# Post-norm transformer block: value weights and x's first piece loaded first, two value tiles ahead of M

## What was changed

Piece 0 of x^T and the value weights are issued ahead of the two loads of wqk. The value bias no longer comes as a 128-row block behind the value weights: one row of it is loaded through ScalarE's queue and spread over the partitions by a product with ones. The 256 value columns of tiles 0 and 1 are computed behind the warm-up, ahead of M; their two score columns follow behind M by separate products of 2 columns. Value tiles 2 and 3 move ahead of the g units. The split of the value weights moves from ScalarE to VectorE, that of x's second piece behind M's, and within a g unit the products with xt_lo come last. There are 9 warm-up products in place of 6.

```diff
-            xt_high(0)
-            act.wait_ge(wv_loaded, 16)
-            nc.scalar.activation(wv_hi[:, :, 0:D], wv_raw, ACT.Copy).then_inc(wv_hi_set, 1)
-            xt_high(1)
+            act.dma_start(bv_row[:], v_row).then_inc(bv_loaded, 16)
+            xt_high(0)
...
             act.wait_ge(wb_lo_set, 1)
             for k in range(DC):
                 nc.scalar.activation(m_hi[:, k, :], ps_m[:, k, 0:D], ACT.Copy, scale=SCALE).then_inc(m_hi_set, 1)
+            xt_high(1)
             xt_high(2)
...
+            load_piece(0)
+            sp.dma_start(wv_raw[:], w_v).then_inc(wv_loaded, 16)
             for f in range(DC):
                 sp.dma_start(wqk[:, f, :], w_qk[f, :, :]).then_inc(wqk_loaded[f], 16)
-            load_piece(0)
-            sp.dma_start(wv_in[:, 0:DC * D + D], w_v).then_inc(wv_loaded, 16)
...
                 pe.wait_ge(const_set, 1)
-                for n in range(WARM_UP):
-                    products(psum[:, 7, 0:P], [(ones[:], ones[:])])
+                keep_busy(WARM_UP)
+                for j in range(EARLY):
+                    value_columns(j, 0, D)
...
                 last.then_inc(m_psum, 1)
+                pe.wait_ge(bv_loaded, 16)
+                products(ps_bv, [(ones[0:1, :], bv_row[:])]).then_inc(bv_psum, 1)
...
+            def value_columns(j, a, b):
+                rows_j, some, bias_part = slice(j * P, (j + 1) * P), slice(a, b), b > D
+                pe.wait_ge(xt_hi_set, pieces_for((j + 1) * P))
+                pe.wait_ge(wv_hi_set, 1)
+                if bias_part:
+                    pe.wait_ge(wb_hi_set, 1)
+                products(ps_v[j][:, some], [(xt_hi[:, k, rows_j], wv_hi[:, k, some]) for k in range(DC)], stop=False)
+                pe.wait_ge(xt_lo_set, pieces_for((j + 1) * P))
+                products(ps_v[j][:, some], [(xt_lo[:, k, rows_j], wv_hi[:, k, some]) for k in range(DC)],
+                         start=False, stop=False)
+                pe.wait_ge(wv_lo_set, 1)
+                if bias_part:
+                    pe.wait_ge(wb_lo_set, 1)
+                last = products(ps_v[j][:, some], [(xt_hi[:, k, rows_j], wv_lo[:, k, some]) for k in range(DC)],
+                                start=False)
...
-                products(ps_v[j], [t for k in range(DC) for t in split_terms(
-                    xt_hi[:, k, rows_j], xt_lo[:, k, rows_j], wv_hi[:, k, :], wv_lo[:, k, :])]).then_inc(v_psum, 1)
+                value_columns(j, D if j < EARLY else 0, DV)
...
-            values(0); values(1)
+            for j in range(TPH):
+                values(j)
             g_unit(0); g_unit(1)
-            values(2); values(3)
             scores(0)
...
+                dve.wait_ge(wv_loaded, 16)
+                nc.vector.tensor_copy(wv_hi[:, :, 0:D], wv_raw[:]).then_inc(wv_hi_set, 1)
+                xt_low(0)
+                dve.wait_ge(wv_hi_set, 1)
+                nc.vector.tensor_tensor(wv_lo[:, :, 0:D], wv_raw[:], wv_hi[:, :, 0:D].bitcast(F32),
+                                        ALU.subtract).then_inc(wv_lo_set, 1)
...
-                xt_low(1)
+                dve.wait_ge(bv_psum, 1)
+                nc.vector.tensor_copy(v_bias[:, 0:D], ps_bv).then_inc(bv_set, 1)
                 for k in range(DC):
                     dve.wait_ge(m_hi_set, k + 1)
...
+                xt_low(1)
...
-WARM_UP = 6
+WARM_UP = 9
+EARLY = 2
```

More of the change, by code:

```diff
@@ L19, with postln_block_kernel @@
 W1, W2 = 0, 1
-def postln_block_kernel(nc, x, x_t, w_qk, w_v, cols, w1_t, w2_t, out):
+def postln_block_kernel(nc, x, x_t, w_qk, w_v, v_row, cols, w1_t, w2_t, out):
     S, D = x.shape
@@ L54, in postln_block_kernel @@
         b1_col, identity, b2_row = column[:, 0:FC], column[:, FC:FC + P], column[:, FC + P:]
-        wv_in = sb("wv_in", [P, DC * D + DV])
-        wv_raw, v_bias = wv_in[:, 0:DC * D].rearrange("p (c d) -> p c d", c=DC), wv_in[:, DC * D:]
+        v_bias, bv_row = sb("v_bias", [P, DV]), sb("bv_row", [1, D])
         bqk = sb("bqk", [P, DC])
@@ L100, in postln_block_kernel @@
             wqk = sb_early("wqk", [P, DC, 2 * D + 2])
+            wv_raw = sb_early("wv_raw", [P, DC, D])
             tern_raw = sb_early("tern_raw", [P, 2, D * FF // P])
@@ L126, in postln_block_kernel @@
         ps_g = [psum[:, bank, :] for bank in (4, 5, 7, 6)]
+        ps_bv = psum[:, 3, 0:D]
         ps_dot = psum[:, 2, 2 * DC:2 * DC + 2]
@@ L141, in postln_block_kernel @@
         wqk_loaded = [sem(f"wqk_loaded{f}") for f in range(DC)]
-        wv_loaded, cols_loaded = sem("wv_loaded"), sem("cols_loaded")
+        wv_loaded, bv_loaded, cols_loaded = sem("wv_loaded"), sem("bv_loaded"), sem("cols_loaded")
+        bv_psum, bv_set = sem("bv_psum"), sem("bv_set")
         xt_loaded = [sem(f"xt_loaded{n}") for n in range(len(PIECES))]
@@ L219, in split_terms, with keep_busy @@
                 return [(l_lo, r_hi), (l_hi, r_lo), (l_hi, r_hi)]
+            def keep_busy(count):
+                for n in range(count):
+                    products(psum[:, 7, 0:P], [(ones[:], ones[:])])
             def setup():
                 pe.wait_ge(const_set, 1)
-                for n in range(WARM_UP):
-                    products(psum[:, 7, 0:P], [(ones[:], ones[:])])
+                keep_busy(WARM_UP)
+                for j in range(EARLY):
+                    value_columns(j, 0, D)
                 for f in range(DC):
@@ L240, in setup @@
                 products(ps_dot, [(ones[:], dot_sum[:])]).then_inc(dot_psum, 1)
-            def values(j):
[L244 to L248, removed]
+            def value_columns(j, a, b):
[13 more added lines that the diff above has]
+                                start=False)
+                if bias_part:
+                    last.then_inc(v_psum, 1)
+            def values(j):
+                if j == 2:
+                    pe.wait_ge(bv_set, 1)
                 elif j == 3:
@@ L259, in values @@
                         pe.wait_ge(v_taken, j - 1)
-                products(ps_v[j], [t for k in range(DC) for t in split_terms(
-                    xt_hi[:, k, rows_j], xt_lo[:, k, rows_j], wv_hi[:, k, :], wv_lo[:, k, :])]).then_inc(v_psum, 1)
+                value_columns(j, D if j < EARLY else 0, DV)
             def g_unit(u):
                 half, c = u // DC, u % DC
-                pe.wait_ge(xt_lo_set, pieces_for((half + 1) * HALF))
+                pe.wait_ge(xt_hi_set, pieces_for((half + 1) * HALF))
                 if half:
@@ L273, in g_unit @@
                         pe.wait_ge(m_hi_set, k + 1)
-                    products(ps_g[u], [(m_hi[:, k, m_c], part[:, k, columns]) for part in (xt_lo, xt_hi)],
-                             start=k == 0, stop=False)
+                    nc.tensor.matmul(ps_g[u], m_hi[:, k, m_c], xt_hi[:, k, columns], start=k == 0, stop=False)
                 for k in range(DC):
@@ L278, in g_unit @@
                         pe.wait_ge(m_lo_set, k + 1)
-                    last = nc.tensor.matmul(ps_g[u], m_lo[:, k, m_c], xt_hi[:, k, columns], start=False,
-                                            stop=k == DC - 1)
-                last.then_inc(g_psum, 1)
+                    nc.tensor.matmul(ps_g[u], m_lo[:, k, m_c], xt_hi[:, k, columns], start=False, stop=False)
+                pe.wait_ge(xt_lo_set, pieces_for((half + 1) * HALF))
+                products(ps_g[u], [(m_hi[:, k, m_c], xt_lo[:, k, columns]) for k in range(DC)],
+                         start=False).then_inc(g_psum, 1)
             def scores(j):
@@ L575, in setup @@
                 nc.vector.tensor_reduce(dot_sum[:, 0:1], bqk[:], AX_X, ALU.add).then_inc(bqk_set, 1)
[L576 to L579, removed]
                 dve.wait_ge(m_psum, 1)
@@ L597, in take_values @@
                 if j == 0:
-                    dve.wait_ge(wv_loaded, 16)
+                    dve.wait_ge(bv_set, 1)
                     dve.wait_ge(const_set, CONSTS)
@@ L601, in take_values @@
                 dve.wait_ge(v_psum, j + 1)
-                nc.vector.tensor_tensor(v_f[:, j, :], ps_v[j], v_bias, ALU.add).then_inc(v_taken, 1)
+                nc.vector.tensor_tensor(v_f[:, j, :], ps_v[j], v_bias[:], ALU.add).then_inc(v_taken, 1)
             def g_low(u):
@@ L848 @@
 PIECES = [(0, 256), (256, 512), (512, 1024)]
-_INS = ["x", "x_t", "w_qk", "w_v", "cols", "w1_t", "w2_t"]
+_INS = ["x", "x_t", "w_qk", "w_v", "v_row", "cols", "w1_t", "w2_t"]
 def kernel(L0_attn_x, L0_attn_W, L0_attn_b, L0_ffn_W1, L0_ffn_b1, L0_ffn_W2, L0_ffn_b2):
@@ L871 @@
         "w_qk": np.concatenate([W[:D], b[:D, None], b[D:2 * D, None], W[D:2 * D]], axis=1).reshape(DC, P, -1),
-        "w_v": np.concatenate([chunks(W[2 * D:].T, DC).reshape(P, -1), np.broadcast_to(b[2 * D:], (P, D))], axis=1),
+        "w_v": chunks(W[2 * D:].T, DC),
+        "v_row": b[2 * D:].reshape(1, D),
         "cols": np.concatenate([b1.reshape(FC, P).T, np.eye(P, dtype=x.dtype), np.broadcast_to(b2, (P, D))], axis=1),
```

## The program it belongs to

```
x: (8, 1024, 256)   W: (768, 256)   W1: (1024, 256)   W2: (256, 1024)
q, k, v = split(x @ W.T + b)                       # 256 columns each
attn = softmax(q @ k.T / 256, axis=1)              # over the rows i
x = layernorm(x + attn @ v)
tern(w) = clip(round(w / mean(|w|)), -1, 1)
h = gelu(x @ tern(W1).T + b1)
x = layernorm(x + h @ tern(W2).T + b2)
```

## Where the time went without the edit

| | |
|---|---|
| time, median of 3 runs | 110.19 us (110.17 to 110.78) |
| the profiled execution's own time | 110.61 us |
| its span, slowest core (core 2) | 108.8 us |
| spans of the eight cores | 106.8 to 108.8 us |
| mean granted TensorE clock of the eight cores | 0.968 to 0.984 |
| busy on core 2: TensorE, VectorE, ScalarE, GpSimd | 98.7, 79.4, 60.0, 37.2 us |
| from start to start of two value products, 258 columns | 0.22 us at clock 0.5, 0.12 us at clock 1.0 |
| the same of two products of 512 columns | 0.43 us at 0.5, 0.23 us at 1.0 |
| weight loads wqk, from issue to landing (median) | 3.6 us |
| value weights and bias wv_in, from issue to landing | 6.7 us |

### One profiled run, no edit

One profiled execution on the slowest core, in us unless ns is written; L12 is line 12 of the kernel. 1 busy time (PEld: TensorE's weight loads), 2 busy tenths in 40 slices (PEclk: granted clock), 3 DMA queues, 4 the chain that ended last, 5 costly groups with the idle time before them and its releaser, 6 DMA issues.

```text
span 108.8 us, 1588 instructions; the slowest of 8 cores (106.8 to 108.8 us)
## 1 busy us (share of the span) xinstructions
PE 98.7 (91%) x538; PEld 85.9 (79%) x538; DVE 79.4 (73%) x167; ACT 60.0 (55%) x101; POOL 37.2 (34%) x80
## 2 busy tenths in 40 slices
PE   6991999999999999999949999999999999999910
PEld 6781978788888888888838889888888989899900
DVE  0007554468799999999799968696998785886751
ACT  4017406959999399867930426125899628832000
POOL 0000000001552243334660953597085082415350
PEclk9998559999999999999999999999999999999999
DMA  3999998500000000000000000000000000201022
GB/s 81 213 244 369 295 316 214 221 0 6 0 0 3 0 0 0 3 6 0 0 0 0 3 0 0 6 0 0 0 0 0 0 0 6 96 3 68 29 96 96
DMA packets 2312, 6.46 MB, mean 59 GB/s; under 512 B 256, under 2 KB 640, under 8 KB 2048
## 3 DMA queue, kind: packets, MB, share of 16 engines
q1 hardware_dynamic: 2304, 6.36, 19.4%
HBM read 5.31 MB, written 1.05 MB: 58 GB/s over the span
## 4 chain that ended last, share of the span: by engine, by line
PE 53%; DVE 20%; ACT 10%; DMA 6%; POOL 3%; issue 3%; SPq 1%; POOLq 1%; ACTq 0%; DVEq 0%
PE psum L214 36%; PE psum L334 8%; DVE s_max L633 6%; DMA wv_in<-in_w_v 6%; ACT p_f L462 4%; PE psum L333 4%; DVE p_lo L650 4%; DVE s_bias L641 3%; DVE g_lo L608 2%; ACT p_hi L467 2%; POOL v_hl L799 2%; PE psum L356 2%; POOL v_scaled L795 1%; PE psum L279 1%; ACT g_hi L455 1%
## 5 line engine op out<-in xcount | busy, mean ns | idle before, releaser
L334 PE MATMUL psum<-v_hl,p_hi 128*128 128x512 f32 x56 | 20.1, 397 | 0.0
L795 POOL TENSOR_TENSOR v_scaled<-v_f,p_rsum 128x256 f32<-128x256 f32 x8 | 6.9, 860 | 30.2 <-DVE p_rsum L646 29.9
L333 PE MATMUL psum<-v_hl,p_lo 128*128 128x256 f32 x56 | 15.8, 283 | 1.5 <-POOL v_hl L799 1.5
L477 ACT ACTIVATE x<-x,shift,rstd 128x256 f32<-128x256 f32 x10 | 6.0, 600 | 18.3 <-POOL shift L813 18.3
L214 PE MATMUL psum<-xt_hi,g_lo 128*128 128x512 f32 x32 | 12.8, 399 | 0.2 <-DVE g_lo L608 0.2
L214 PE MATMUL psum<-xt_lo,g_hi 128*128 128x512 f32 x32 | 12.5, 390 | 0.0
L214 PE MATMUL psum<-xt_hi,g_hi 128*128 128x512 f32 x32 | 12.5, 390 | 0.0
L333 PEld LDWEIGHTS psum<-v_hl,p_lo 128*128 128x128 f32 x56 | 10.6, 189 | 2.1 <-issue 1.7
L334 PEld LDWEIGHTS psum<-v_hl,p_hi 128*128 128x128 f32 x56 | 10.5, 188 | 2.1
L462 ACT ACTIVATE p_f<-psum,s_bias 128x1024 f32<-128x1024 f32 x8 | 8.9, 1114 | 5.2 <-DVE s_bias L641 5.2
L494 ACT ACTIVATE p_f<-psum,column 128x512 f32<-128x512 f32 x16 | 10.6, 688 | 1.4 <-PE psum L214 1.4
(11 more groups left out here) (94 smaller groups left out, 242.5 us busy)
## 6 DMA issues: line engine op xcount, KB each, us to landing
tern_raw<-in_w_t SPq DMA_DIRECT2D x2, 1024.0 KB, 11.7
x<-in_x SPq DMA_DIRECT2D x2, 512.0 KB, 15.5
out<-x SPq DMA_DIRECT2D x3, 256.0 KB, 2.4
wqk<-in_w_qk SPq DMA_DIRECT2D x2, 257.0 KB, 3.6
p_f<-in_x_t SPq DMA_DIRECT2D x2, 256.0 KB, 6.6
p_f<-in_x_t SPq DMA_DIRECT2D x1, 512.0 KB, 7.7
wv_in<-in_w_v SPq DMA_DIRECT2D x1, 384.0 KB, 6.7
out<-x SPq DMA_DIRECT2D x2, 128.0 KB, 1.9
```

The source lines that it names most:

```text
L333: nc.tensor.matmul(*low, start=False, stop=False)
L334: last = nc.tensor.matmul(*high, start=False, stop=j == TILES - 1)
L795: nc.gpsimd.tensor_tensor(v_scaled[:], v_f[:, j, 0:D], p_rsum[:, j:j + 1].broadcast_to([P, D]), ALU.mult).then_inc(v_scaled_set, 1)
```

## Forecast, written ahead of the run

TensorE was taken to bound the kernel: M's end at 10.8 plus 8.2 us put first scores at about 19.0, 0.4 earlier; with half clock costing some 1.5 us on a core, this was weighed to 110.7 us, range 108.7 to 112.5.

## Measured

Slower: a run takes 2.7% more time than it did.

The kernel after took 113.66 us (median of 4 executions, 112.83 to 115.96) against 110.48 us of the kernel before in the same session; over the executions that are compared it took 1.027 times as long, interval 1.018 to 1.036. Left out of comparisons of times are executions over 1.5% above the fastest of their kernel, or with the cores of one die longer at a lower clock: the profiled one of this kernel (115.96 us, through core 7) and, further down, one of the first run, three of the third, three of the fifth and one of the sixth (111.27 to 120.64 us). The rows on cores and clock in the table are from the 18 executions of the kernel before that were timed beside the experiments, and from three of the kernel after.

The account below looks back on a forecast made before the run.

Parts of the forecast that it names:

- the price of half clock on the slowest core: Behind M: a 3 us half-clock stretch costs some 1.5 us on a core, and the slowest of eight counts; weighed to 110.7 us.
- TensorE sets the end, and a shift of the first scores reaches the end whole: TensorE, busy 91% of the span, sets the end; a shift in the first scores' start reaches it nearly whole.
- M starts near 7.6 us and ends near 10.8: M, ahead of the scores: estimated to start near 7.6 us, after x's first piece, and end near 10.8.
- 8.2 us of work behind M, first scores at about 19.0 at full clock: Bias, small score-column products, value tiles, g units and an uncovered g split after M: 10.8 + 8.2 = about 19.0 us.
- 0.4 us earlier than before on the slowest core: First scores at about 19.0 us, full clock throughout, against 19.43 before: 0.4 us earlier on the slowest core.
- Half clock behind M lasts some 3 us and costs 1.5 us on a core: In the tiny products behind M: a half-clock stretch of 3 us would cost some 1.5 us on a core.
- The tiny products are nearly as empty as the old gap: Behind M: about 2 us of tiny products leave TensorE nearly as empty as the old gap did.
- The other side: no core at half clock, and about 109.0 us: No core at half clock, wqk landing half a microsecond sooner: about 109.0 us; faster by over 1% had chance 0.25.

Follow-up runs that it names:

- the first run: The kernel after with value tiles 2 and 3 put back behind the g units: 111.5 us, 1.0083 times the kernel before.
- the third: The first run with the bias row's product also put ahead of the early value tiles: 109.17 us in the one execution compared.
- the fifth: The kernel after with its twelve 2-column products behind M made 258 columns wide: 111.24 and 111.74 us in the two executions compared.
- the sixth: The third with its twelve 2-column products behind M made 258 columns wide: 109.86 us, 0.9948 times the kernel before.

## Review

### Why the prediction was wrong

The main cause of the loss: the change put work in series behind M that had been covered or stood elsewhere, and it gained no half-clock time for it. Among cores of one clock band the kernel after is 2.2 to 2.9 us longer (111.2 against 108.3 us on cores at clock 0.963 to 0.970), and the mean clock is the same (0.975 against 0.976). The largest part is the order. With value tiles 2 and 3 ahead of the g units, nothing is left to compute while g is split into high and low parts, and TensorE waits 1.62 us ahead of the first scores in place of 0.20. That order alone, put into the kernel before, cost 1.43% (112.05 us, 1.6 us more); put back in the kernel after, the time fell from 113.66 to 111.5 us. With the order put back and the bias row's product of 0.62 us moved ahead of M, cores that stayed at full clock behind M spanned 105.2 to 105.8 us, about level with the 105.3 us of the four cores of the kernel before that had the highest mean clock.

The step of the prediction that failed is the price of half clock on the slowest core. It put a half-clock stretch of 3 us and a cost of 1.5 us on a core, and the forecast holds less than 1 us of it (110.2 us before, less 0.4, and about 0.9 make 110.7). Core 4 of the kernel after was at half clock for nearly 7 us (from 11.0 to nearly 18) and took 12.36 us from M's end to its first scores (9.91 to 22.27), where a core at full clock took 9.20: 3.2 us more. It spans 111.6 us at mean clock 0.963; the slowest cores of the executions that are compared span 111.1 to 112.1, at 0.962 to 0.969. The prediction's own 19.0 us for the first scores at full clock, with 3.2 in place of 1.5, gives 22.2 against 22.27 measured, 2.8 us later than before.

Point by point:

- *TensorE sets the end, and a shift of the first scores reaches the end whole.* Right. From the first scores to the end of the span take 88.8 to 89.5 us on every core of every trace.
- *M starts near 7.6 us and ends near 10.8.* The start was right (7.0 to 7.8 us on seven of the eight cores), in part by luck: it was reckoned from the landing of the weights, and on a core at full clock M followed the early value products with no wait for the weights. The end was not: M took 1.9 to 2.1 us on six cores, since the 3.17 us read for it came from a core on which it was slower. M ended 0.8 to 1.7 us sooner on seven of the eight cores.
- *8.2 us of work behind M, first scores at about 19.0 at full clock.* The work measured 9.2 us (9.37 to 18.57 on a core at full clock): the bias row took 0.62 in place of 0.4, the twelve small products 1.34 in place of 1.0, and the uncovered wait 1.62 in place of 1.44. With the earlier M the two errors cancel, which is luck: two cores at full clock started at 18.57 and 18.86.
- *0.4 us earlier than before on the slowest core.* The difference is that of a sum at full clock and the 19.43 us of a core that had been at half clock for 6 us, and so it hid that the work had grown. The same work at full clock takes 6.10 us from the first value product to the first scores (measured with the old order and no half clock); from 10.57 that is an estimated 16.7 us. Like for like, 19.0 was 2.3 us later, not 0.4 earlier. The forecast leaned on half clock going or shrinking on the slowest core, and it did neither.
- *Half clock behind M lasts some 3 us and costs 1.5 us on a core.* Right for cores with a short stretch, wrong for those that count: of the 24 cores of the executions that are compared, 8 are in the clock band that goes with 3.4 us and 12 in that of nearly 7. Cores with a stretch of 3.4 us started their scores at 19.7 to 20.4 us, 1.2 to 1.8 later than the core at full clock; the one with nearly 7 us started at 22.27. In each execution that is compared the slowest core had a mean clock of 0.962 to 0.969, as had that of the kernel before (0.966 to 0.969).
- *The tiny products are nearly as empty as the old gap.* Borne out by what followed. Made 258 columns wide, and so computing more, they left seven of eight cores at full clock, and the time fell by about 2 us to 111.24 and 111.74. In the kernel before, an idle stretch of some 2 us went ahead of the drop; here TensorE was issuing products all the time, of 2 columns each.
- *The other side: no core at half clock, and about 109.0 us.* Not reached by any run with this order. With wide products, cores at full clock behind M whose M was not late spanned 107.5 to 108.2 us, with the wait of 1.62 us and the bias row still in place; the time above 111 came from one core at half clock (110.0 us) and one whose M started late, at 8.66 us (109.8).

Why computing tiles ahead saved nothing: it took twelve products of 258 columns, 0.12 us each, from behind M, and left twelve of 2 columns at 0.11 us. Each product has a weight load of its own, also of 128 columns when the product has 2, and these loads follow each other at the same 0.11 us; that they set the pace is the likely reason, but no run changed them. The Trainium skill ("TensorE: Matmul & The Clock Gate", LDWEIGHTS (loading the stationary operand)) puts a weight load of 128 columns at an estimated 128 / 1.2 = 107 ns; the 0.11 us from start to start agree, while the record of a single load in the trace is longer, 0.19 us, and overlaps the next. At half clock the same products took 0.21 us.

The early tiles had a price too. They stand ahead of M. With wide products, the old order and the bias row ahead, M started at 9.07 us on a core whose early products still ran at half speed (0.42 us a pair), in place of 7.0 on another, and the kernel took 109.86 us. With warm-up products in place of the early tiles it took 107.84 us (0.9765 times the kernel before). So the change has a part that pays: with the value weights loaded first and no early tiles TensorE does not stand idle behind M, and no core falls to half clock there. At full clock that kernel is no shorter than the kernel before (105.8 against 105.3 us); the gain is the clock.

Left open: why some cores keep half speed until about 9 us and others leave it before 5, with the same instructions from 1.05 us on, and why the stretch of half clock is 3.4 us on some cores and nearly 7 on others. Two cores with nearly 7 us, one of the kernel after and one with the order put back, had waited 0.73 and 0.57 us inside M for the second half of wqk; but so had a core with 3.4 us (0.66). No run tried to set either.

### What to carry to other kernels

Before a sum is set against a time of the old kernel, bring both to the same clock; on a kernel whose cores differ in granted clock, compare cores of one clock band, and price the core that will be slowest, not a middling one. Splitting a few columns off a product saved next to nothing here (0.11 of 0.12 us remained), and twelve such products in a row brought half clock on the wide work behind them. When independent work is moved ahead of a producer, look at what it had been covering: here a split that then cost a wait of 1.6 us.

### What the runs showed of the hardware

- On cores 0 to 3 of the kernel after TensorE fell to half clock between 12.5 and 13.3 us, about where a row of products of 2 columns, issued without a gap, ended. With the same twelve products 258 columns wide seven of eight cores did not fall (at 14 us granted clock 0.50 on core 2 of the kernel after, 1.00 on core 6 of the wide kernel). Width is not all: core 4 of the kernel after fell at 11.0 and core 1 of the wide kernel at 11.3, each after a wait of over 0.7 us inside M. The row's busy share was 1.00 in both: it doesn't tell them apart.
- In the opening the granted clock reads 1.00 on every core, while the length of the products says otherwise: 0.42 us for a pair of 256 columns on one core, 0.23 on another, in the same kernel. The Trainium skill ("TensorE: Matmul & The Clock Gate", "What's actually happening") says that the throttled state is the default and activity releases it, which the slow opening agrees with. The Trainium skill ("TensorE: Matmul & The Clock Gate", "Seeing it yourself") also warns that clock events in traces were seen to be unreliable; here the lengths of products were the better clock.
- M's eight rows took 1.91 us on some cores of the kernel after and 3.17 on core 2 of the kernel before. Two things lengthen them: a wait for the second half of their weights (0.73 us on core 4 of the kernel after), and slow products in the opening (the median record of one product of M was 0.63 us on core 2 of the kernel before, 0.38 on its core 3, where M took 2.07 us).
